# Moving the shared expert's first output products from ahead of the routed tiles to behind them

**Trace summary.** One profiled execution on the slowest core, in us unless ns is written; L12 is line 12 of the kernel. 1 busy time (PEld: TensorE's weight loads), 2 busy tenths in 40 slices (PEclk: granted clock), 3 DMA queues, 4 the chain that ended last, 5 costly groups with the idle time before them and its releaser, 6 DMA issues.

```text
span 469.1 us, 13799 instructions
## 1 busy us (share of the span) xinstructions
PE 417.9 (89%) x4332; PEld 338.6 (72%) x4332; DVE 303.7 (65%) x1071; ACT 282.2 (60%) x708; POOL 247.9 (53%) x283
## 2 busy tenths in 40 slices
PE   1577789999999999978888999999999999987995
PEld 1555567777777777756764899998999999973664
DVE  3764757899989989897985344444444444440987
ACT  4055388788767887757762466676677667751110
POOL 1070000655566666766767756665666666661342
PEclk9979799999999999999999999999999999997999
DMA  8999991122122212238634889677787757744998
GB/s 270 332 352 299 301 298 42 59 70 82 70 70 70 70 70 70 94 108 244 182 104 138 262 256 306 187 240 226 202 247 240 245 161 212 230 137 176 411 384 309
DMA packets 57056, 91.78 MB, mean 196 GB/s; under 512 B 7744, under 2 KB 43714, under 8 KB 56976
## 3 DMA queue, kind: packets, MB, share of 16 engines
q1 hardware_dynamic: 44592, 63.26, 44.9%
q0 software_dynamic: 10080, 25.45, 14.8%
q10 hardware_dynamic: 2304, 2.10, 1.3%
HBM read 84.00 MB, written 40.82 MB: 266 GB/s over the span
## 4 chain that ended last, share of the span: by engine, by line
PE 62%; DVE 15%; ACT 9%; issue 7%; SPq 4%; DMA 2%; ACTq 1%; POOLq 0%; POOL 0%; DVEq 0%
PE ps_low L1279 31%; PE ps L1279 24%; PE ps_low L1336 4%; DVE nmax L822 3%; ACT probt L584 3%; PE ps L1459 2%; ACT kpair L590 2%; SPq L380 1%; SPq L369 1%; SPq L322 1%; ACT qt L597 1%; ACT wring L511 1%; DMA x_sb<-slot_rows 1%; DVE h_all L806 1%; DMA x_sb<-x 1%
## 5 line engine op out<-in xcount | busy, mean ns | idle before, releaser
L486 POOL DMA_INDIRECT y_rows<-x_sb x114 | 112.2, 984 | 63.2 <-issue 49.3
L1279 PE MATMUL ps_low<-probt,vaug 128*128 128x128 f32 x912 | 121.7, 277 | 2.2 <-ACT probt L552 2.2
L1279 PEld LDWEIGHTS ps_low<-probt,vaug 128*128 128x128 f32 x912 | 110.8, 192 | 4.6 <-ACT probt L552 4.0
L545 ACT COPY vaug<-wring 128x512 f32 x115 | 70.9, 616 | 32.1 <-issue 29.0
L1241 DVE TENSOR_TENSOR probt<-probt,ps_low 128x128 f32<-128x128 f32 x100 | 28.8, 288 | 89.4 <-issue 81.9
L1279 PE MATMUL ps<-wring,probt 128*128 x228 | 68.6, 383 | 1.8 <-DVE probt L1021 1.4
L459 POOL DMA_INDIRECT slot_rows<-row,slot_ix x48 | 48.4, 1009 | 16.9 <-issue 16.6
L459 POOL DMA_INDIRECT slot_rows<-xring,slot_ix x48 | 47.2, 983 | 17.7 <-issue 17.4
L425 POOL TENSOR_TENSOR rs<-rv,minus_half 128x2 f32<-128x2 f32 (+1 forms) x20 | 13.1, 657 | 81.2 <-DVE nm L816 81.2
L1009 DVE TENSOR_SCALAR x_sb<-ps,x_sb 128x256 f32<-128x256 f32 x114 | 54.5, 478 | 1.1 <-PE ps L1279 1.0
L822 DVE TENSOR_REDUCE nmax<-ps_low 128x8 f32<-128x1024 f32 x32 | 38.9, 1217 | 17.1 <-PE ps_low L1279 17.1
(11 more groups left out here) (232 smaller groups left out, 735.6 us busy)
## 6 DMA issues: line engine op xcount, KB each, us to landing
wring<-wexp SPq DMA_DIRECT2D x115, 384.0 KB
x_sb<-slot_rows SPq DMA_DIRECT2D x115, 129.0 KB
x_sb<-y_rows SPq DMA_DIRECT2D x16, 768.0 KB, 6.8
slot_rows<-pads SPq DMA_DIRECT2D x1, 8256.0 KB, 34.4
x_sb<-x SPq DMA_DIRECT2D x3, 2048.0 KB, 18.5
slot_rows<-pads SPq DMA_DIRECT2D x5, 516.0 KB, 10.0
x_sb<-x SPq DMA_DIRECT2D x4, 512.0 KB, 5.4
out<-h_all ACTq DMA_DIRECT2D x16, 128.0 KB, 6.5
```

Source lines behind the costliest of these rows:

```text
L486: nc.gpsimd.indirect_dma_start(out=y_dram, out_offset=bass.IndirectOffsetOnAxis(ap=xy[:, q, TO_AT:TO_AT + 1].bitcast(I32), axis=0), in_=xy ...
L545: nc.scalar.copy(wst[:, v % 2, :], wring[:, ds(slots.pop(v), 1), 0:KT * 2 * INTER].rearrange("p a n -> p (a n)")).then_inc(S("wst_ready"), 1)
L1279: return nc.tensor.matmul(*a, **k)
```

**Timings so far.**

- time, median of 3 runs: 468.79 us (468.64 to 469.83)
- the profiled execution's own time: 471.01 us
- its span in the profile: 469.1 us
- TensorE busy: 417.9 us (89%)
- VectorE busy: 303.7 us (65%)
- ScalarE busy: 282.2 us (60%)
- GpSimd busy: 247.9 us (53%)
- mean granted TensorE clock: 0.977

**Reference program.**

```python
shared = silu(x @ sg_w.T) * (x @ su_w.T) @ sd_w.T        # 256 -> 2 x 256 -> 256
h_e = silu(einsum('th,eih->eti', x, eg_w)) * einsum('th,eih->eti', x, eu_w)
routed = einsum('eti,ehi,te->th', h_e, ed_w, comb)       # comb: 6 weights a token
return h + shared + routed
```

**Modification.** The first quarter's up products, SiLUs and multiplications stay where they are; its four output products go behind the tiles, between the second and the third up product of the second quarter, and each begins with an identity product of `h_all`, as those of the other quarters do. VectorE's four additions into `h_all` go; in the drain it reads the first four images' sums from PSUM as it does those of the others. The multiplications of the second quarter stay at their place in VectorE's drain loop (`MUL_AT`, at its third step). TensorE still waits for the first quarter's multiplications ahead of the tiles.

```diff
-            def shared_out(j):
-                for n in range(4):
-                    hb = h_all[:, 4 * j + n, :]
-                    dve.wait_ge(S("shared_done"), 4 * j + n + 1)
-                    nc.vector.tensor_tensor(hb, hb, psD[n % 2][:, 0:D], ALU.add).then_inc(S("h2_ready"), 1)
...
             shared_mul(0)
-            shared_out(0)
...
-                    if b - 1 < 4:
-                        dve.wait_ge(S("h2_ready"), b)
-                        rest = h_all[:, b - 1, :]
-                    else:
-                        dve.wait_ge(S("shared_done"), b)
-                        rest = psL[(b - 1) % 4][:, 0:D]
+                    dve.wait_ge(S("shared_done"), b)
+                    rest = psL[(b - 1) % 4][:, 0:D]
...
-            def shared_down(j):
-                pe.wait_ge(S("sh_chain"), 2 * j + 2)
-                for n in range(4):
-                    wait(pe, S("h2_ready"), 4 * j + n - 1)
-                    both(psD[n % 2][:, 0:D], lambda k: sht[:, j % 2, k, n * P:(n + 1) * P],
-                         lambda k: sd_sb[:, k, :]).then_inc(S("shared_done"), 1)
...
             pe.wait_ge(S("y_ready"), FIRST)
-            shared_down(0)
+            pe.wait_ge(S("sh_chain"), 2)
             pe.wait_ge(S("tab_ready"), TABLES)
...
-                if t == FIRST + 1:
-                    pe.wait_ge(S("h2_ready"), 4)
...
-                    if b >= 8:
+                    if b >= 4:
                         pe.wait_ge(S("fin_pair"), b - 3)
...
-            for m in range(4):
-                late_up(1, m)
+            late_up(1, 0)
+            late_up(1, 1)
+            late_down(0)
+            late_up(1, 2)
+            late_up(1, 3)
```

More of the change, by code:

```diff
@@ L232, in build @@
         psS, psT = ps[0:2], ps[2:4]
-        psG, psU, psD, psL = ps[0:2], ps[2:4], ps[4:6], ps[4:8]
+        psG, psU, psL = ps[0:2], ps[2:4], ps[4:8]
         s = {}
@@ L253, in build @@
                      "pos_done", "key_read", "d_chain", "pool_step", "gu_done", "gu_silu", "sh_chain", "counted",
-                     "shared_done", "h2_ready", "row_ready", "t_chain", "t_count", "t_cum", "t_past", "t_rows",
+                     "shared_done", "row_ready", "t_chain", "t_count", "t_cum", "t_past", "t_rows",
                      "tab_ready", "xt_done", "xt_ready",
```

**Effect.** The edit cost 0.68% of the run time.

The changed kernel takes 471.9 us (median of 20 runs, 470.47 to 474.4), the kernel before, beside it, 468.63 us (20 runs, 466.64 to 471.35). The ratio is 1.0068, 95% interval 1.005 to 1.0086: slower by 3.2 us, between 2.3 and 4.0.

A forecast was written before the change was run, and what follows sets the result against it. The prediction took SyncE's row feed to bound the tiles and VectorE, in order and held by the later quarters' products, the drain: 468.8 - 0.3 (front) + 4.0 (drain) = 472.5 us, between 470.5 and 473.4 us.

The forecast's parts named there:

- The front: Start of the tiles: TensorE begins some 3.5 us sooner, but rows land at the same times; 0.3 us kept.
- the forecast 0.3 us: Ahead of the tiles: the part of the 3.5 us earlier start counted as kept; the rest turns into waiting.
- The drain: Behind the tiles: four identity-and-product groups, 1.30 us each, 5.2 us in all, make the drain 4.0 us longer.
- The step that failed: Drain: VectorE's second-quarter multiplication, its second half near 439.9 us instead of 436.0, makes VectorE about 3.9 us late.
- this chain for the tiles: At the 51st tile the chain of waits leaves TensorE: rows issued at 314.15 us land 4.47 us later.
- small pauses: Drain: later quarters' products come 5.2 us late less the small pauses they had; drain put at 4.0 us longer.
- The sum: Whole kernel: 468.8 - 0.3 + 4.0 = 472.5 us; slower by over 0.3% given a chance of 0.85.
- the lost front gain: Tiles: of TensorE's 3.5 us earlier start only 0.3 us is kept, as SyncE's queue issues rows at the same times.
- the length of the four groups: Drain, between the second and third up product: an identity and a product take 1.30 us, four take 5.2 us.

The follow-up runs named there:

- these light kernels: Kernel before and front half alone (products ahead of tiles left out), both loading a quarter of weight columns behind the 14th tile: 472.72 us (1.0057), 471.81 us (1.0055).
- the one with the later multiplication: Changed kernel with the second quarter's two multiplications at the fifth step of VectorE's drain loop in place of the third: 472.76 us, ratio 1.0067.
- the one with light loads: Changed kernel loading only a quarter of each expert's weight columns behind the 14th tile, with GpSimd clearing the ring at the start: 474.18 us, ratio 1.0089.

**Why the prediction was right in size, and where it went wrong.**

- **The front: 3.5 us sooner forecast, 2.96 us won, about 0.3 us kept.** Without the four products TensorE turned to its next tiles 8.54 us after the first up product in place of 11.50: 2.96 us sooner, 0.5 less than forecast, because already the first of these transposes waited 1.51 us for its rows. In the changed kernel's profile the lead was gone by the tile whose rows landed 6.69 us after their issue (37.48 us behind the first up product against 36.85). SyncE's queue had issued those rows at about the same time in both kernels (30.75 and 31.22 us behind the first up product), as forecast. With the products left out and nothing put in the drain, the kernel took 468.69 us, 0.9978 of before (0.9947 to 1.0009). In the profiles with the full loads, the stretch from the first up product to the drain was 173.3 to 174.4 us in three kernels without the products and 174.2 us in two with them. The mean difference is the forecast 0.3 us; with such a spread, and with 0.3 us put down in the forecast without a working, that the two meet is in part luck. That most of the 3.5 us is lost is not. With three quarters of the weights' bytes left out of the loads, it was 172.2 us without the products against 174.8 us with them, so by these traces it is the feed that spends the gain. The times of two of these light kernels, with and without the products and alike otherwise, don't confirm it: 1.0057 and 1.0055 of before, where 0.6% between them was expected. So that the loads' bytes are the reason is argued from single profiles, and not shown. The Trainium skill, on its page "DMA: Bandwidth & Descriptors", section "Latency and other measured facts", has a transfer's fixed cost shrink when the load on memory is lighter. The traces agree in part: rows landed after 2.54 us at one place with light loads, 4.78 and 6.69 us with full ones, but 4.81 us at another with light ones.

- **The drain: four groups of an identity and an output product, 1.30 us each, 5.2 us of TensorE.** Measured: 5.18 us, from 426.59 to 431.77 us in the changed kernel's timeline.

- **The step that failed: that VectorE carries the delay.** The prediction let VectorE's two multiplications for the second quarter start 3.9 us late and carry that on, in order and nearly without pauses, to the end; the products of the later quarters, late as well, were only to hold it there. They did start late: the second began 14.41 us into the drain in place of 11.38, 3.0 us. But that is not what made the drain longer. With these multiplications two steps later in VectorE's loop, where they wait for nothing, the kernel still took 472.76 us (1.0067 of before) and its drain 48.7 us, against 48.1 with the stall and 44.5 before. VectorE then stood idle for 1.90 and 1.03 us ahead of the third quarter's multiplications: up to the last quarter it is held by TensorE's products and doesn't hold them. The chain of waits runs over TensorE alone, from the drain's first up product to the end of the last quarter's up products, in the profile of before as well. The prediction took up this chain for the tiles and not for the drain.

- **The main cause of the 3.3 us, then:** up to the last quarter's up products the drain is a gapless chain of TensorE's products, and the change hangs 5.18 us more into it. With the drain's half of the change alone, and the work ahead of the tiles as it was, the kernel took 472.99 us, 1.0076 of before (1.0038 to 1.0114), and the drain 48.1 us.

- **Why 3.7 us and not 5.2.** In the pair of profiles the drain grew from 44.46 to 48.13 us. The forecast had 4.0 us, with "small pauses" taken off the 5.2. The clock rose sooner in the changed kernel's profile, which gave back 1.04 us, and TensorE's pause ahead of the last output products, where it waits for VectorE's last multiplication, shrank from 1.34 to 0.84 us. The pause recurs: 1.34 to 2.24 us in the four drains without the added products, 0.83 or 0.84 us in the four with them. So a part of the 5.18 us fills time in which TensorE had stood waiting, and here the forecast was right in kind. The clock is no lasting discount: in the profile with the products left out ahead of the tiles and nothing put in the drain the clock rose sooner too, and then the loads of the result rows ended the drain, at 44.7 us. Over the four drains with the added products and the four without, the means are 48.2 and 44.6 us, 3.6 us apart.

- **The sum.** Forecast 472.5 us from 468.8, so +3.7 us; measured 471.9 from 468.63, +3.3 by the medians and 2.3 to 4.0 by the interval. Two terms held, the lost front gain and the length of the four groups; the path by which the second reaches the end was the wrong one, and that it gave nearly the same length was luck.

**What to carry to other kernels.**

Work that an engine does while it would soon wait for a transfer anyway can cost next to nothing: leaving it out brought some 0.3 us of 3.5 here. Moved to where that engine's own chain sets the end, it costs its length less the pauses that the chain had: 3.6 us of 5.18 here, with the clock's share in it. So read the chain of waits at both places of a move, and price what is taken away by how long the next transfers lag, not by the length of the work. A stall that appears on a second engine behind the moved work need not be what costs: move the stalled work out of the way and see whether the end moves.

**What the runs showed of the hardware.**

How long TensorE's clock stays low at the start of the drain varies between profiles. TensorE stands idle for 4.1 to 4.7 us ahead of the drain in all of them. Two stretches of the drain's start (us, busy time and count of each engine, granted clock, share of the DMA engines, GB/s), first of the kernel before, then of the changed one:

```profile
424.64:430.64 6.00, 6.00 (x7) 2.52 (x8) 0.00 (x0) 0.60 (x1) 0.98 (x1) 0.50 0.30 88
430.64:434.64 4.00, 4.00 (x10) 1.72 (x9) 1.43 (x2) 0.60 (x1) 0.72 (x1) 0.98 1.02 426
```

```profile
421.07:425.07 4.00, 4.00 (x5) 1.84 (x6) 0.00 (x0) 0.18 (x1) 0.79 (x1) 0.50 0.13 39
425.07:429.07 4.00, 4.00 (x16) 2.76 (x15) 0.68 (x1) 1.01 (x2) 0.00 (x0) 1.00 0.93 336
```

At 0.50, which is 1.2 GHz, for 6 us in one and 4 us in the other, with the same products running and after 4.07 and 4.27 us of idling. Where the same eight records open the drain they take 5.69 us in the changed kernel, 6.32 us in the one with the later multiplication and 5.40 us in the one with light loads. A microsecond of the drain is thus decided by when the clock rises, in a comparison of effects of 3 us. The Trainium skill ("TensorE: Matmul & The Clock Gate", section "What's actually happening") has half speed as the state of an idle array, and says that the point of the rise differs from run to run; the traces agree, with 0.50 after the idling and 4 to 6 us until the rise in these two.
